# A shared expert's last 64 gate and up columns as three products over rounded weights and rests side by side, and the first tile's last down product moved

### What does this kernel compute?

```python
# x: (B*S, D) rows after the norm, D = 192; Wsg, Wsu: (192, 928); Wsd: (928, 192)
shared = jax.nn.silu(x @ Wsg) * (x @ Wsu) @ Wsd
routed = ...          # 128 routed experts, capacity 192 rows each
return routed + shared
```

### What does the change do?

The last piece's 64 columns get a weight tile `s_we` that holds the 64 rounded columns and the 64 rests beside each other, so that one matmul forms both products; three matmuls replace five. The two halves of the bank are then added: ScalarE copies the rests' half to `s_ends`, VectorE adds the other half, and silu and the multiplication read `s_ends`. The last down product of tile 0 (`FM` to `SM`) is issued after the first four pieces of tile 1.

```diff
+        s_we = keep("s_we", [128, 2, 4 * LAST], F32R)
+        s_ends = s_inter[FM % 2][2 * LAST:4 * LAST, :]
...
+                def s_ends_part(o, width, alone=False):
+                    act.wait_ge(s_ends_mm, o + 1)
+                    act.wait_ge(s_lo_ready, SM * o + FM - 1)
+                    act.activation(s_ends[:, 0:width], up_banks(FM, alone)[0][2 * LAST:4 * LAST, 0:width],
+                                   ACT.Copy).then_inc(s_ends_half, 1)
...
+                act.wait_ge(s_lo_set, 2 * PIECES)
+                act.activation(s_we[:, :, 0:2 * LAST], s_hi[:, :, FM * 128:FM * 128 + 2 * LAST], ACT.Copy)
+                act.activation(s_we[:, :, 2 * LAST:4 * LAST], s_lo[:, :, FM * 128:FM * 128 + 2 * LAST],
+                               ACT.Copy).then_inc(s_we_set, 1)
...
                     silu(j, 1, 2)
-                    s_silu(o, WIDTH, 7)
+                    s_ends_part(o, WIDTH)
                     inter_part(j, 1, 0)
                     s_hi_part(o, WIDTH, 6)
+                    s_silu(o, WIDTH, 7)
+                    silu(j, 1, 3)
                     s_hi_part(o, WIDTH, 7)
-                    silu(j, 1, 3)
                     s_half(o, PER_PAIR * j + ADDED_AHEAD, WIDTH, TILES, 0)
                     split_x(j, 2)
                     inter_part(j, 1, 1)
...
+                    if m == FM:
+                        pe.wait_ge(s_we_set, 1)
+                        pe.matmul(gate_bank[:, 0:width], s_we[:, 0, :], data[0], start=True, stop=False)
+                        pe.matmul(gate_bank[0:2 * LAST, 0:width], s_we[:, 0, 0:2 * LAST], data[1], start=False, stop=False)
+                        pe.matmul(gate_bank[:, 0:width], s_we[:, 1, :], data[2], start=False, stop=True).then_inc(s_ends_mm, 1)
+                        return
...
+                def s_down_all(o, width, tiles, alone):
+                    s_down(o, width, tiles, 0, alone, range(FM))
+                    s_down(o, width, tiles, 1, alone, range(END_AT))
+                    s_down(o, width, tiles, 0, alone, range(FM, SM))
+                    s_down(o, width, tiles, 1, alone, range(END_AT, SM))
+                    s_down(o, width, tiles, 2, alone)
...
-                    s_down(o, WIDTH, TILES, 0)
+                    s_down(o, WIDTH, TILES, 0, parts=range(FM))
                     turn_rows(j, 2)
                     count_rows(j, 4, 0)
-                    s_down(o, WIDTH, TILES, 1)
+                    s_down(o, WIDTH, TILES, 1, parts=range(END_AT))
+                    s_down(o, WIDTH, TILES, 0, parts=range(FM, SM))
+                    s_down(o, WIDTH, TILES, 1, parts=range(END_AT, SM))
                     down(j, 1, 0)
...
+                def s_ends_sum(o, width, alone=False):
+                    dve.wait_ge(s_ends_half, o + 1)
+                    dve.tensor_tensor(s_ends[:, 0:width], up_banks(FM, alone)[0][0:2 * LAST, 0:width], s_ends[:, 0:width],
+                                      ALU.add).then_inc(s_ends_ready, 1)
...
                     gated(j, 1, 2)
-                    s_mul(o, WIDTH, 7)
+                    s_ends_sum(o, WIDTH)
                     inter_low(j, 1, 0)
                     s_lo_part(o, WIDTH, 6)
+                    s_mul(o, WIDTH, 7)
                     s_lo_part(o, WIDTH, 7)
                     gated(j, 1, 3)
                     s_sum(o, WIDTH, TILES, 0)
```

More of the change, by code:

```diff
@@ L64 @@
 END = 3
+END_AT = 4
 PACKED_BANKS = (0, 6, 5, 2, 7, 0, 1, 2)
@@ L395, in build @@
         s_lo_set = sem("s_lo_set")
+        s_we_set = sem("s_we_set")
         sd_hi_set = sem("sd_hi_set")
@@ L456, in build @@
         added = sem("added")
+        s_ends_half = sem("s_ends_half")
+        s_ends_ready = sem("s_ends_ready")
         s_end_ready = sem("s_end_ready")
@@ L461, in build @@
         sg_mm = sem("sg_mm")
+        s_ends_mm = sem("s_ends_mm")
         su_mm = sem("su_mm")
@@ L962, in s_silu @@
                 def s_silu(o, width, m, alone=False):
-                    act.wait_ge(sg_mm, SM * o + m + 1)
+                    if m < FM:
+                        act.wait_ge(sg_mm, FM * o + m + 1)
+                    else:
+                        act.wait_ge(s_ends_ready, o + 1)
                     if alone == PACKED and m < FM:
@@ L967, in s_silu @@
                     r = 128 if m < FM else LAST
-                    act.activation(s_gate[m % 2][0:r, 0:width], up_banks(m, alone)[0][0:r, 0:width],
+                    gate_in = up_banks(m, alone)[0] if m < FM else s_ends
+                    own = slice(0, 128) if m < FM else slice(3 * LAST, 4 * LAST)
+                    act.activation(s_gate[m % 2][own, 0:width], gate_in[0:r, 0:width],
                                    ACT.Silu).then_inc(s_gate_ready, 1)
+                def s_ends_part(o, width, alone=False):
[3 more added lines that the diff above has]
+                                   ACT.Copy).then_inc(s_ends_half, 1)
                 def s_hi_part(o, width, m):
@@ L994, in s_alone @@
                     s_silu(o, width, 0, True)
-                    for m in range(1, SM):
+                    for m in range(1, FM):
                         s_silu(o, width, m, True)
                         s_hi_part(o, width, m - 1)
-                    s_hi_part(o, width, SM - 1)
+                    s_ends_part(o, width, True)
+                    s_hi_part(o, width, FM - 1)
+                    s_silu(o, width, FM, True)
+                    s_hi_part(o, width, FM)
                     for t in range(tiles):
@@ L1031, in _ @@
                 s_hi_part(0, width, 5)
+                s_ends_part(0, width, PACKED)
+                s_hi_part(0, width, 6)
                 s_silu(0, width, 7, PACKED)
-                s_hi_part(0, width, 6)
                 s_silu(1, AHEAD[1][1], 0, ALONE)
@@ L1045, in _ @@
                 weights(last)
-                for m in range(3, SM):
+                for m in range(3, FM):
                     s_silu(1, width, m, ALONE)
                     s_hi_part(1, width, m - 1)
-                s_hi_part(1, width, SM - 1)
+                s_ends_part(1, width, ALONE)
+                s_hi_part(1, width, FM - 1)
+                s_silu(1, width, FM, ALONE)
+                s_hi_part(1, width, FM)
                 act.wait_ge(h1_out, 32 * B)
@@ L1066, in _ @@
                 pairs = load_pairs(act, act_n)
-                for m in range(2, SM):
+                for m in range(2, FM):
                     s_silu(2, width, m, ALONE)
                     s_hi_part(2, width, m - 1)
-                s_hi_part(2, width, SM - 1)
+                s_ends_part(2, width, ALONE)
+                s_hi_part(2, width, FM - 1)
+                s_silu(2, width, FM, ALONE)
+                s_hi_part(2, width, FM)
                 first_k = load_first(act, act_n)
@@ L1344, in s_up @@
                     gate_bank, up_bank = up_banks(m, alone)
[L1345 to L1350, removed]
+                    if m == FM:
[4 more added lines that the diff above has]
+                        return
+                    for col, ps, done in ((m * 128, gate_bank, sg_mm), (UP + m * 128, up_bank, su_mm)):
+                        cols = slice(col, col + 128)
                         passes = ((data[0], s_hi[:, 0, cols]), (data[0], s_lo[:, 0, cols]), (data[1], s_hi[:, 0, cols]),
@@ L1353, in s_up @@
                         for i, (x, w) in enumerate(passes):
-                            mm = pe.matmul(ps[0:r, 0:width], w, x, start=i == 0, stop=i == 4)
+                            mm = pe.matmul(ps[:, 0:width], w, x, start=i == 0, stop=i == 4)
                         mm.then_inc(done, 1)
@@ L1394, in s_alone @@
                         s_up(o, data, width, m, True)
[L1395 to L1399, removed]
+                    s_down(o, width, tiles, 0, END, range(FM))
+                    s_down(o, width, tiles, 1, END, range(END_AT), bank_free=(y_ready, rows_out))
+                    s_down(o, width, tiles, 0, END, range(FM, SM))
+                    s_down(o, width, tiles, 1, END, range(END_AT, SM))
+                    s_add(0, loads)
+                    s_down(o, width, tiles, 2, END)
+                    s_add(1, loads)
+                    s_add(2, loads)
                 last = B - 1
@@ L1432, in _ @@
                 s_up(1, data_1, AHEAD[1][1], 1, ALONE, 7)
-                s_down(0, width, tiles, 0, PACKED, range(4, SM))
+                s_down(0, width, tiles, 0, PACKED, range(4, FM))
                 pe.wait_ge(set_dve, 1)
@@ L1442, in _ @@
                 mm.then_inc(full_turned, 1)
+                s_down(0, width, tiles, 0, PACKED, range(FM, SM))
                 s_down(0, width, tiles, 1, PACKED)
@@ L1452, in _ @@
                 s_up(1, data_1, width, 7, ALONE)
-                for t in range(tiles):
-                    s_down(1, width, tiles, t, ALONE)
+                s_down_all(1, width, tiles, ALONE)
                 at, width, tiles = AHEAD[2]
@@ L1473, in _ @@
                 s_up(2, data, width, 7, ALONE)
```

(24 more changed lines are left out.)

### Where does the old version spend its time?

One profiled execution on the slowest core, in us unless ns is written; L12 is line 12 of the kernel. 1 busy time (PEld: TensorE's weight loads), 2 busy tenths in 40 slices (PEclk: granted clock), 3 DMA queues, 4 the chain that ended last, 5 costly groups with the idle time before them and its releaser, 6 DMA issues.

```text
span 661.5 us, 17464 instructions
## 1 busy us (share of the span) xinstructions
PE 643.8 (97%) x4877; PEld 618.5 (93%) x4878; DVE 507.8 (77%) x1553; ACT 373.7 (56%) x893; POOL 227.0 (34%) x326
## 2 busy tenths in 40 slices
PE   8999999999999999989999999999999999999997
PEld 7999889999899888879999999999999999999997
DVE  2668888888888888585878787878787878686863
ACT  1466666666566676454646464646464646464643
POOL 3222333433423310122343434343434343434340
PEclk9999999999999999999999999999999999999999
DMA  8364544535544222622435353545454544444452
GB/s 245 109 189 149 162 136 146 162 122 153 166 140 143 94 94 58 175 48 53 113 87 140 80 135 84 130 95 122 102 111 114 109 116 106 117 106 117 106 121 56
DMA packets 75045, 79.54 MB, mean 120 GB/s; under 512 B 6490, under 2 KB 66794, under 8 KB 75019
## 3 DMA queue, kind: packets, MB, share of 16 engines
q1 hardware_dynamic: 61498, 64.55, 32.2%
q0 software_dynamic: 11760, 12.31, 12.3%
q10 hardware_dynamic: 1760, 2.39, 1.2%
HBM read 51.91 MB, written 19.32 MB: 108 GB/s over the span
## 4 chain that ended last, share of the span: by engine, by line
PE 74%; DVE 11%; issue 5%; DMA 5%; SPq 2%; ACT 1%; POOL 1%; DVEq 1%; POOLq 0%; ACTq 0%
PE bank L1354 22%; PE bank L1319 12%; PE bank L1371 7%; PE bank L1131 6%; PE bank L1152 5%; PE bank L1182 3%; PE bank L1372 3%; PE bank L1333 2%; DVE stats L1537 2%; PE bank L1334 2%; PE bank L1335 2%; DMA h<-txt 2%; DMA down_w<-wdn 1%; DVE h L1573 1%; DVE w_raw L1648 1%
## 5 line engine op out<-in xcount | busy, mean ns | idle before, releaser
L1839 DVE TENSOR_TENSOR s_inter<-s_gate,bank 128x384 f32<-128x384 f32 (+1 forms) x112 | 60.2, 538 | 43.1 <-PE bank L1354 35.0
L1371 PE MATMUL bank<-s_dn,s_in_hi 128*128 128x384 f32 (+1 forms) x287 | 87.7, 367 | 1.0 <-DVE s_in_lo L1847 1.0
L968 ACT ACTIVATE s_gate<-bank 128x384 f32<-128x384 f32 (+1 forms) x112 | 53.2, 477 | 57.6 <-PE bank L1354 57.1
L764 POOL DMA_INDIRECT result<-y_rows,put_idx x40 | 66.5, 1662 | 55.9 <-DVE y_rows L1826 40.2
L1354 PE MATMUL bank<-all_hiA,s_hi 128*128 (+4 forms) x210 | 73.8, 351 | 2.1 <-DVE s_inter L1839 2.1
L1372 PE MATMUL bank<-s_dn,s_in_lo 128*128 128x192 f32 (+1 forms) x287 | 72.1, 251 | 0.0
L1354 PE MATMUL bank<-all_B,s_hi 128*128 (+4 forms) x210 | 70.2, 334 | 0.0
L1354 PE MATMUL bank<-all_B,s_lo 128*128 (+4 forms) x210 | 70.2, 334 | 0.0
L1354 PE MATMUL bank<-all_loA,s_hi 128*128 (+4 forms) x210 | 70.0, 333 | 0.0
L1354 PE MATMUL bank<-all_hiA,s_lo 128*128 (+4 forms) x210 | 69.8, 332 | 0.0
L960 ACT ACTIVATE gate<-bank 116x192 f32<-116x192 f32 x80 | 26.5, 331 | 66.7 <-PE bank L1319 66.5
(11 more groups left out here) (242 smaller groups left out, 2154.6 us busy)
## 6 DMA issues: line engine op xcount, KB each, us to landing
raw_gu<-wgu SPq DMA_DIRECT2D x22, 464.0 KB, 3.6
raw_gu<-wgu SPq DMA_DIRECT2D x44, 232.0 KB, 5.0
patches<-xp SPq DMA_DIRECT2D x14, 588.0 KB, 4.4
down_w<-wdn SPq DMA_DIRECT2D x22, 348.0 KB
result<-s_rows POOLq DMA_DIRECT2D x12, 288.0 KB, 7.0
result<-h SPq DMA_DIRECT2D x16, 192.0 KB
yw_rows<-y SPq DMA_DIRECT2D x16, 192.0 KB
all_hiA<-y_hiA SPq DMA_DIRECT2D x16, 162.5 KB, 2.6
```

What stands on the lines that cost most here:

```text
L764: pool.indirect_dma_start(acc[:, :], bass.IndirectOffsetOnAxis(ap=put_idx[:, h:h + 1], axis=0), y_rows[:, h, :], None, compute_op=ALU.add) ...
L968: act.activation(s_gate[m % 2][0:r, 0:width], up_banks(m, alone)[0][0:r, 0:width], ACT.Silu).then_inc(s_gate_ready, 1)
L1371: pe.matmul(bank[0:r, 0:2 * D], s_in_hi[:, m, rows], s_dn[:, m, :], start=m == 0, stop=False)
L1839: dve.tensor_tensor(s_inter[m % 2][0:r, 0:width], s_gate[m % 2][0:r, 0:width], up, ALU.mult).then_inc(s_inter_ready, 1)
```

### How long did it take before?

| | |
|---|---|
| time, median of 3 (lowest to highest) | 663.7 us (662.99 to 664.05) |
| the profiled execution: its time, its span | 663.42 us, 661.5 us |
| TensorE matmuls, busy share of the span | 643.8 us, 97% |
| VectorE | 507.8 us, 77% |
| ScalarE | 373.7 us, 56% |
| GpSimd | 227.0 us, 34% |
| mean granted TensorE clock, share of full speed | 0.997 |
| chain that ended last: TensorE, VectorE | 74%, 11% |

### What was predicted before the run?

TensorE, never idle in the loop, was taken as the bound. Ten turns, each about 1.25 us longer (1.6 us wait, 0.35 us saved), add 12.5 us to 663.7 us, other blocks about 0: 676 us, range 670 to 680 us.

### Did it help?

The edit cost 2.4% of the run time.

The changed kernel takes 679.38 us (median of 4 runs, 678.35 to 680.30) beside 663.88 us (median of 4): ratio 1.0238, 95% interval 1.0223 to 1.0252. One of the four runs of the kernel before took 2635.14 us; the ratio leaves it out, and the median of the other three is 663.70 us. The changed kernel is slower by about 15.5 us. The profiled execution took 678.35 us, its span is 676.7 us (before: 661.5 us), and the granted clock is 0.999 of full speed.

What follows compares the result with a forecast made beforehand.

Steps and rivals of the forecast that it cites:

- What bounds the loop: In the loop TensorE has no idle time (100.00 of 100.00 us): removed work comes off the time, new waits add.
- The main cause: In each loop turn, TensorE waits about 1.6 us ahead of down, since the moved product delays a chain of 2.65 us.
- What the passes save: In the last piece, two of five products go, 0.17 us apart: about 0.35 us saved per block of 384 rows.
- The longer path through copy and sum: Added copy and sum lie on ScalarE and VectorE, which have room; the moved down product gives their chain time to finish.
- The step that failed: In the four blocks outside the loop, the longer chain through copy and sum eats the 0.35 us each: about 0.

### Why the forecast of slower held, and which term was too small

**What bounds the loop: right.** The forecast said that in the loop TensorE is always busy, so that saved products come off and new waits of TensorE add up. The kernel went from 663.9 to 679.4 us although TensorE's busy time fell by 4.9 us; the only wait that TensorE shows in the loop is a new one of 13.9 us in all.

**The main cause: right, and shown.** The main cause of the slowdown is a wait of TensorE ahead of `down`, the down product of one of the turn's two routed experts: 1.56 us in each of ten turns, less 0.30 us that the passes save, makes 12.6 of the 15.5 us. The forecast said that `down`, which needs the rest of that expert's activations (inter), hangs on tile 0's last product through the order of the lists (s_half, s_sum, split of the next expert's rows, rest of inter), and that the move leaves TensorE 1.05 us of work to cover a chain of 2.65 us. Measured were 2.63 us of chain (from the moved product at 401.45 to `down` at 404.08), 1.07 us of work (from 401.45 to 402.52, where the next product could have started), and a wait of 1.56 us (1.39 us by the profile's idle time) where 1.6 us was said. With only the move made in the loop, the five passes kept, the kernel took 679.6 us and had the same 13.9 us of waits. With every operation of the change kept, and only the split of the rows and inter's parts placed ahead of s_half and s_sum in the lists of ScalarE and VectorE, it took 666.7 us, and the wait shrank to 0.39 us (0.21 us by the profile's idle time). No data tied inter to tile 0; only the order of two lists did.

The Trainium skill says in "Perfetto Trace Analysis", section "Tensor Engine Instruction (MATMUL, LD_WEIGHTS)", that ScalarE and VectorE are strict first-in, first-out queues. The traces agree: ScalarE stood 0.98 us ahead of s_half while the rows behind it were ready to be split, and with the split placed first, it split them without waiting for that product.

**What the passes save: right, a little less.** The forecast had 0.35 us for two products at 0.17 us. From the last piece's first product to the next product after it, five passes took 0.89 us (391.10 to 391.99) and three take 0.59 us (396.25 to 396.84): 0.30 us. The two lines of the kernel before:

```profile
391.10 0.35 PE L1354 MATMUL bank<-all_hiA,s_hi 128*64 x1
...
391.99 0.25 PE L1319 MATMUL bank<-x_hiA,gu_hi 128*116 128x192 f32 x1
```

1.56 - 0.30 us makes 1.26 us a turn; the turns grew by 1.27 us, and ten of them by 12.7 us where 12.5 us was forecast.

The Trainium skill gives in "TensorE: Matmul & The Clock Gate", section "Back-to-back issue gap", 2.5 ns and the number of columns at 2.4 GHz for an isolated product, which makes an estimate of about 162 ns for 384 columns. The trace of the changed kernel shows 175 ns at a granted clock of 1.00 (four in a row from 416.02 to 416.72), for products that are not isolated but each have a weight load ahead of them; so the measurement is somewhat above the estimate.

**The longer path through copy and sum: half said.** The forecast only said that the moved product gives it time. It does: `s_last` (the last piece's rounded part and rest), which the product reads, is complete at 400.89 and the product starts at 401.45. That the product needs this time was shown by putting it back to its old place in the loop: TensorE then waits 1.0 us a turn for the rest of s_last, and the kernel takes 674.5 us, still 10 us above before. At its old place the three-pass form costs more than the 0.30 us that it saves.

**The step that failed: "in the four blocks outside the loop the longer chain through copy and sum should eat the 0.35 us each: about 0".** For the last block it held: from the loop's end to the kernel's end it is 25.2 us, and 25.3 us before. For the three ahead of the loop it was too small: in the profiled runs the loop starts 2.6 us later than before, and with these three blocks put back to five passes and the old order the kernel took 676.2 instead of 679.4 us. The term was sized as if copy and sum were all that is added. The third block shows what was missed: in VectorE's list the rest of piece 6 stands behind the multiplication of piece 7, and thus behind the whole path of copy, sum and silu, and TensorE waits for it in the middle of tile 0, 1.20 us by the profile's idle time and 1.35 us start to start. Less 0.43 us of shorter waits and 0.30 us of products that fall away, that makes about 0.6 us; 0.63 us was measured. The remaining 2.0 us are a later landing of an expert's weights. It was only 0.4 and 1.0 us later in two other kernels whose blocks ahead are the same, and whether the change causes it isn't settled. As the loop's part was right within 0.2 us, this term makes up most of the 3.4 us by which the result lies above the forecast of 676 us, near the upper end of its range.

### What carries over to other kernels?

Before an operation is moved later on a saturated engine, follow what the other engines do with its result, and what stands behind that in their lists: a wait on one entry delays all the entries after it, though they need nothing of it. Where a chain across engines is just as long as the work that covers it, as here with 2.65 us each, moving its start by 1.6 us costs all of the 1.6 us, and a saving of 0.3 us cannot pay for it. With the independent entries moved ahead of the one that waits, the wait here fell from 1.56 to 0.39 us. That the changed kernel then still took 666.7 us beside 664.3 us shows the other half of the lesson: an operation added to a path has to be traced to everything behind it, too.

### What did the runs show of the hardware?

The first product with the new weights took 0.24 us to the next start where the others took 0.17 to 0.18 us, so three passes cost 0.59 us, and not three fifths of 0.89 us, which would be 0.53 us. How the first product's longer step comes about was not tried. ScalarE took up the first expert's down weights between 279.52 and 282.19 us in six profiled runs, though the load was issued between 271.06 and 272.38 us in all of them: from issue to uptake it was 8.4 to 10.6 us, and the latest issue did not give the latest uptake.
